# The last four batches of an MoE router handled singly, with the index comparison moved up

**Profiler page.** The page is one execution under the profiler, slowest core; times in us unless marked ns, Lnnn a source line. Parts: engine busy times, 40 slices in busy tenths (PEclk is TensorE's granted clock), DMA queues, the critical chain, the costliest instruction groups (busy, mean ns, idle before and its releaser), DMA issues.

```text
span 345.8 us, 5679 instructions
## 1 busy us (share of the span) xinstructions
PE 271.2 (78%) x1621; PEld 195.7 (57%) x1621; DVE 223.0 (64%) x792; ACT 172.4 (50%) x511; POOL 153.2 (44%) x161
## 2 busy tenths in 40 slices
PE   2497879999999999740069999999940199999994
PEld 1164546666666667430048888888740146777754
DVE  3989869999898998840045456665522785875233
ACT  3356748777777876430025434334300367656740
POOL 3222131867677686677500555555751632231000
PEclk9879989999999999955569999999985579999999
DMA  7979745333433311011140443233113533111112
GB/s 230 240 190 212 218 137 146 115 113 126 162 128 107 117 40 34 31 50 55 47 117 30 141 129 126 83 120 115 48 38 125 180 97 109 40 30 30 33 30 61
DMA packets 41323, 36.15 MB, mean 105 GB/s; under 512 B 3457, under 2 KB 37010, under 8 KB 41293
## 3 DMA queue, kind: packets, MB, share of 16 engines
q1 hardware_dynamic: 33740, 27.11, 27.5%
q0 software_dynamic: 3328, 6.59, 5.6%
q10 hardware_dynamic: 4224, 2.10, 2.0%
HBM read 20.16 MB, written 15.99 MB: 105 GB/s over the span
## 4 chain that ended last, share of the span: by engine, by line
PE 62%; DVE 13%; issue 8%; DMA 6%; POOL 6%; ACT 2%; SPq 1%; POOLq 0%; DVEq 0%; ACTq 0%
PE ps L1228 9%; PE ps L1240 9%; PE ps L1281 9%; PE ps L1273 9%; PE ps L1073 5%; POOL slots L442 3%; PE ps L1123 3%; PE ps L1206 3%; DMA xs<-slots 2%; PE ps L1067 2%; PE ps L1156 2%; DVE qab L885 2%; PE ps L1082 2%; PE ps L1083 2%; DMA ac<-pairs 1%
## 5 line engine op out<-in xcount | busy, mean ns | idle before, releaser
L442 POOL DMA_INDIRECT slots<-xa,row_u x64 | 64.5, 1007 | 28.4 <-issue 15.1
L492 POOL DMA_INDIRECT pairs<-ys,slot_tok x40 | 41.2, 1031 | 49.0 <-issue 29.7
L615 ACT ACTIVATE hid<-ps,bcol 128x384 f32<-128x384 f32 x64 | 30.4, 525 | 63.9 <-PE ps L1228 63.5
L1240 PEld LDWEIGHTS ps<-w,hid 128*128 128x128 f32 x320 | 39.7, 192 | 2.3 <-issue 1.0
L1240 PE MATMUL ps<-w,hid 128*128 128x128 f32 x320 | 40.0, 275 | 0.7 <-issue 0.7
L1228 PE MATMUL ps<-xeT,w 128*128 128x256 f32 (+1 forms) x128 | 39.9, 441 | 0.4 <-DVE xeT L932 0.4
L1281 PEld LDWEIGHTS ps<-f,hid 128*128 128x128 f32 x256 | 31.0, 192 | 10.4 <-ACT hid L645 6.4
L1273 PE MATMUL ps<-hT,f 128*128 128x512 f32 x64 | 34.2, 640 | 1.5 <-ACT hT L633 1.5
L1281 PE MATMUL ps<-f,hid 128*128 128x128 f32 x256 | 32.9, 278 | 0.8 <-ACT hid L645 0.8
L645 ACT ACTIVATE hid<-ps,vec 128x512 f32<-128x512 f32 x32 | 21.9, 684 | 22.8 <-PE ps L1273 22.8
L918 DVE TENSOR_SCALAR xs<-xs 128x128 f32<-128x128 f32 x40 | 8.7, 294 | 32.9 <-DMA xs<-slots 32.9
(11 more groups left out here) (159 smaller groups left out, 594.5 us busy)
## 6 DMA issues: line engine op xcount, KB each, us to landing
w<-in_w SPq DMA_DIRECT2D x16, 256.0 KB, 4.4
pairs<-res SPq DMA_DIRECT2D x8, 512.0 KB, 4.1
ac<-pairs SPq DMA_DIRECT2D x8, 512.0 KB, 3.9
slots<-empty SPq DMA_DIRECT2D x8, 330.0 KB, 7.5
xs<-slots SPq DMA_DIRECT2D x8, 330.0 KB, 4.1
x<-in_x SPq DMA_DIRECT2D x4, 512.0 KB, 6.7
out<-res ACTq DMA_DIRECT2D x8, 256.0 KB, 2.2
rows<-mod_rows SPq DMA_DIRECT2D x14, 128.0 KB, 3.3
```

The costliest lines, as they stand in the source:

```text
L442: pool.indirect_dma_start(slot_d[:, :], bass.IndirectOffsetOnAxis(row_u[:, t, k:k + 1], 0), xa[:, t, :], None, bounds_check=SLOTS - 1, oob ...
L492: pool.indirect_dma_start(pair_d[:, :], bass.IndirectOffsetOnAxis(slot_tok[q][:, t:t + 1], 0), ys[q][:, t, :], None, bounds_check=TOPK * T ...
L615: act.activation(hid[:, q, k, a:b], ps[:, 2 + 2 * (k % 2) + i, 0:b - a], ACT.Gelu, bias=bcol[:, q, k:k + 1]).then_inc(gelu_ok, 1)
L1240: ins = pe.matmul(ps[:, 6 + i, at:at + P], hid[:, q, k, P * t:P * t + P], w2[:, q, k, :], start=(k == 0), stop=(k == HB - 1))
```

**Old kernel.**

| quantity | value |
|---|---|
| time, median of 3 | 347.9 us |
| time of the profiled execution | 347.6 us |
| span of its instructions | 345.8 us |
| TensorE busy | 271.2 us, 78% of the span |
| VectorE busy | 223.0 us, 64% |
| ScalarE busy | 172.4 us, 50% |
| GpSimd busy | 153.2 us, 44% |
| the 64 scatters (L442) on GpSimd | 64.5 us |
| chain that ended last | PE 62%, DVE 13%, issue 8%, DMA 6%, POOL 6% |

**Computes.**

```python
x = x + attention(rmsnorm(x, norm1_scale), ...)
# moe(rmsnorm(x, norm2_scale), ...)
probs = jax.nn.softmax(xf @ router_W + router_b, axis=-1)
topk_probs, topk_idx = jax.lax.top_k(probs, TOPK)              # TOPK = 2
for eid in range(E):                                           # E = 8
    mask = (topk_idx == eid).reshape(-1)
    idx = jnp.nonzero(mask, size=CAPACITY, fill_value=n * TOPK)[0]   # CAPACITY = 640
    tok, choice = (idxc // TOPK, idxc % TOPK)
    h = gelu(xf[tok] @ W1[eid] + b1[eid]) @ W2[eid] + b2[eid]
    out = out.at[tok].add(gate[:, None] * h)
```

**Modification.** The groups of the router are six pairs and four groups of one batch (batches 12, 13, 14 and 15), where they were seven pairs and two groups of one. `route_hot` of a group is called directly behind its `route_top`, in step s where s-3 is the group's last batch, and no longer in the middle of the step after. The wait for ScalarE's tanh of the group before stands behind the search for the maxima. The two banks outside bank 7 belong to the last two groups as before, so batches 12 and 13 are both in bank 7.

```diff
-GROUPS = tuple((b, 2) for b in range(0, BATCH - 2, 2)) + ((BATCH - 2, 1), (BATCH - 1, 1))
+GROUPS = tuple((b, 2) for b in range(0, BATCH - 4, 2)) + tuple((b, 1) for b in range(BATCH - 4, BATCH))
...
                 dve.wait_ge(logit_ok, g + 1)
-                wait(dve, tanh_ok, g)
                 for t in range(n):
                     dve.max(top[:, t, :], logit[:, t, :]).then_inc(top_ok, 1)
                 dve.wait_ge(top_ok, tiles_of(g).stop)
+                wait(dve, tanh_ok, g)
                 dve.tensor_tensor(ldiff[:, 0:n], top[:, 0:n, 1], top[:, 0:n, 0], ALU.subtract).then_inc(ldiff_ok, 1)
...
-                if s - 4 in ENDS:
-                    route_hot(ENDS[s - 4])
                 if live(key, 2):
...
                 if s - 3 in ENDS and live(key, 1):
                     route_top(ENDS[s - 3])
+                    route_hot(ENDS[s - 3])
...
                 if s - 3 in ENDS and not live(key, 1):
                     route_top(ENDS[s - 3])
+                    route_hot(ENDS[s - 3])
```

**After the run.** Run time went up by 0.64%.

The changed kernel takes 350.1 us (median of 10 runs, 348.96 to 352.31) against 347.99 us (median of 10 runs, 346.8 to 349.41). The ratio is 1.0064, 95% interval 1.0046 to 1.0081: 2.1 us slower, where 1.3 us had been forecast.

The account below looks back on a forecast made before the run. GpSimd's nearly back-to-back scatters set the end, following VectorE's x1 of batch 14 through GpSimd's norm. Terms 0.91 + 0.6 - 0.13 = 1.4 us gave 349.2 us, range 348.0 to 350.2.

Parts of the forecast that it names:

- The earlier rows of batches 12 and 13 are worth nothing.: GpSimd's scatters: batches 12 and 13 get rows earlier, but older scatters are still to issue, so no gain.
- The shared bank adds a wait of the projection for raw to a step that had none: 0.91 us.: TensorE's output projection: its first product moves from 134.30 to about 135.21 us, plus 0.91 us.
- The slots of batch 12 ahead of raw add 0.6 us in the next step.: VectorE, next step: four short instructions ahead of its read of the logits, estimated at 0.6 us.
- The shorter search gives 0.13 us back at x1 of batch 14, and the norm of batch 14 passes the sum on to every later scatter.: VectorE's two-tile search and comparison: 1.36 against 1.49 us, minus 0.13; GpSimd's norm passes the sum to later scatters.
- The sum is 1.4 us, and the rest of the kernel does not change.: Ahead of batch 14's attention output: 0.91 + 0.6 - 0.13 = 1.4 us, with nothing else in the kernel changed.
- first term: TensorE's output projection waits for VectorE's read of the logits in the shared PSUM bank: plus 0.91 us.
- a gift of 0.13 us: VectorE's search and comparison of two tiles, 1.36 us against 1.49 us for the four-tile search: minus 0.13 us.
- second term: VectorE places and writes batch 12's slots ahead of its read of the logits: plus 0.6 us.
- The term put at nothing: Everything outside the stretch ahead of batch 14's attention output: claimed not to change, so no time added.
- The rival, "idle time of VectorE swallows the first term": VectorE's idle time between the two steps absorbs the 0.91 us; 0.5 us or less left, 348.3 us; within 0.3%: chance 0.28.

Follow-up runs that it names:

- bank 6: Changed kernel with logits and counts of batches 12 and 13 in bank 6 instead of 7, their count matmuls ahead of num: 349.24 us, ratio 1.003.
- raw first: Changed kernel with VectorE's read of a group's logits issued ahead of the slots of the group before: 348.42 us, ratio 1.0017.
- TensorE kept busy: Changed kernel with four extra unread matmuls, two ahead of num of batch 15 and two ahead of its output's transposes: 349.25 us, ratio 1.0044.

**Why the prediction was right in kind and too small.**

Four names are used here. Raw is VectorE's read of the router's logits out of PSUM, the slots are the row numbers that VectorE works out for the scatters, x1 is the attention output of a batch, and the norm of a batch is GpSimd's instruction on the squares of its x1. Distances are counted from GpSimd's norm of batches 10 and 11, in one trace per kernel.

The main cause: batches 12 and 13, as groups of their own, put VectorE's raw and the slots of the group before it ahead of TensorE's output projections, so that TensorE's work for batch 15 came 1.5 us later; and with that delay the last projection stood behind a fall of TensorE's granted clock, which added 0.6 us. Together that is 2.13 us at the last scatter in the trace; the medians of ten runs differ by 2.1 us. With the new groups alone the kernel took 349.97 us (ratio 1.0056, interval 1.003 to 1.0081); with the moved comparison alone 346.95 us (0.9982, 0.9959 to 1.0005).

- **"The earlier rows of batches 12 and 13 are worth nothing."** Right. Behind the norm of batch 15 the last scatter starts 18.85 us later in both kernels, and what held GpSimd back ahead of it were the norms of batches 14 and 15 (1.93 and 1.15 us in place of 1.50 and 0.38).
- **"The shared bank adds a wait of the projection for raw to a step that had none: 0.91 us."** Right, and measured 1.02 us: the projection for batch 13 came 13.43 us behind the norm of batches 10 and 11, where it came at 12.41. Raw started where the forecast had it, at 12.81 us (forecast 12.80). TensorE's first instruction behind it came 0.42 us later and not 0.33, and the start of the projection before the change had been read off the chain as 134.30 us, where the timeline has 134.23. With the two groups in another bank, and the counts ahead of num (TensorE's product of the attention state with the queries), the wait was gone and the distance 12.40 us. The wait is the kernel's own, a semaphore for the groups in bank 7, and no run shows what happens without it in that bank; the traces show its price, 0.33 to 0.42 us from the start of raw to the start of the projection.
- **"The slots of batch 12 ahead of raw add 0.6 us in the next step."** Right in kind, and too large: 0.43 us. With raw issued ahead of the slots in both steps 0.88 us of the 1.45 came back.
- **"The shorter search gives 0.13 us back at x1 of batch 14, and the norm of batch 14 passes the sum on to every later scatter."** This step failed. The search did give time back there: from raw to x1 of batch 14 it took 1.64 us in place of 1.84, and the norm of batch 14 came 1.15 us later (23.96 us in place of 22.81), less than the 1.4 us of the forecast. But the norm of batch 14 doesn't set the scatters. That of batch 15 does, the last one that waits, 2.08 or 2.09 us behind x1 of batch 15 in seven traces. In the kernel after, what leads to this x1 behind raw is TensorE's chain: VectorE had done its search and x1 of batch 14 and then stood idle for 0.28 us until TensorE's products came (146.53 us). So the time given back was worth nothing. In the run with the comparison alone the norm of batch 14 came 0.27 us later and the last scatter only 0.09 us.
- **"The sum is 1.4 us, and the rest of the kernel does not change."** This is the step that made the forecast too small. The projection of batch 14 came 1.02 + 0.43 = 1.45 us later. That this is so near to 1.4 is in part luck: a first term that was 0.11 us too small and a gift of 0.13 us that doesn't reach the scatters stood against a second term that was 0.17 us too large. (On 347.9 us it gives 349.3 us, where the forecast wrote 349.2.) The term put at nothing is what the clock costs in the work behind it. Before the change the clock fell from 1.00 to 0.50 inside the last projection (0.83 us for its four instructions); after the change the work was behind the fall (1.22 us, and 0.81 in place of 0.51 us for the logits ahead of it): 2.32 us in place of 1.72 from the logits to x1. With four matmuls that nobody reads in the two pauses of 0.96 and 0.83 us the clock stayed at 1.00, that stretch took 1.59 us and the last scatter came 0.70 us earlier. In the kernel after, the clock fell with no pause of TensorE over 0.97 us in the 14 us ahead of it; with these two pauses filled it fell 30.3 us behind the norm of batches 10 and 11, in place of 26.7 us.
- **The range.** 1.0064 stands for 350.2 us beside a median of 347.99 us, the upper end of the range or just over it. It was too narrow above, since it held no case in which a delay brings a second one with it.
- **The rival, "idle time of VectorE swallows the first term".** It fell: the projection on TensorE waits for raw itself, whatever idle time VectorE has later. VectorE still idled 0.51 us ahead of its next state (0.77 us before), and the first term came in full.

What stays open is what makes the clock fall where it does, and how much of it the timed runs contain. The late raws did not bring the fall forward: it came 26.5 us behind the norm of batches 10 and 11 before the change, 26.7 and 27.0 us in the two traces with both long waits for raw, 27.1 us with raw issued first, 27.4 us with bank 6 and 27.6 us with the comparison alone. Each is one trace, and no kernel was traced twice, so how far this moment moves from one execution to the next isn't known. The 0.6 us are therefore shown for these traces and for the kernel with the pauses filled; that they make up the same share of the 2.1 us in the medians is likely and not shown. The median of the kernel with bank 6 is also at least 0.7 us above what its trace up to the last scatter gives; this stays open.

**What to carry to other kernels.**

The logits, a small result, share a PSUM bank with the output projection of each step here, and TensorE waited for VectorE's read of them once per group: once for the pair of batches 12 and 13 (0.40 us), and twice when they were single (0.97 and 0.89 us), with VectorE's older work, the slots, ahead of the read. If groups are to be small near the end, issue the read first: that gave back 1.5 of 2.1 us here, 0.9 us by itself and 0.6 us since the last work came ahead of the fall of the clock. Another bank gave 1.8 us in the trace, but only 0.9 us in the medians. And to find what sets a chain of back-to-back instructions, look for its last instruction that waited for another engine, not for the one with the longest wait: here the norm of batch 15 (1.15 us), not that of batch 14 (1.93 us).

**What the hardware showed that was not expected.**

A delay of 1.5 us on TensorE cost 2.1 us, as the granted clock fell from 1.00 to 0.50 at the start of the last logits and ahead of the last projection, though TensorE had paused for at most 0.97 us at a time in the 14 us ahead of it. The fall itself had hardly moved in the stage (26.5 and 26.7 us); the work that came late met the lower clock, and the last projection took 1.22 us in place of 0.83. The clock also differed between executions: between 49 and 52 us it stood at 0.95 before and at 0.50 after, and at 1.00 in two other traces with the same moved comparison (raw first, and TensorE kept busy); the norm of batches 10 and 11 started between 120.65 and 123.10 us over seven traces. Distances inside the stage agreed within 0.02 us at both projections in the three traces with the new groups and the old bank and order, where the times of ten runs spread over 3 us.
